# Attention scores of three key tiles taken as increments on the tile before, in one PSUM bank pair

### What does this kernel compute?

```python
# x: (8, 512, 128); 16 heads of 64
x = x + layernorm(attention(layernorm(x)))
x = x + layernorm(experts(layernorm(x)))      # 8 experts, each token goes to one

# attention, per batch element and head
q, k, v = split(xn @ w_qkv)
q, k = rope(q), rope(k)                       # the first token is left as it is
dots = q @ k.T * SCALE                        # (512 queries, 512 keys), SCALE = 1/8
attn = softmax(dots)
out = attn @ v
```

### Which lines change?

The product with `negm` is issued for key tile 0 alone, as the first of the group. Tiles 1 to 3 no longer start the banks anew: they add to what is in them the products of the queries with the difference between this key tile and the tile before. GpSimd takes these differences in place in `qk` (three subtractions of 128 x 128 per pair, last tile first), after the rounding for the maxima. ScalarE rounds the 384 columns of differences into `qk_hi` over the rounded keys, once the four products for the maxima of that pair are done, and VectorE takes `qk_lo` after that.

```diff
+            def differ(j):
+
+                pool.wait_ge(hi_done, j + 1)
+                for kt in range(KT - 1, 0, -1):
+                    here, there = (qk[:, j % 2, 1, i * P:(i + 1) * P] for i in (kt, kt - 1))
+                    ins = g.tensor_tensor(here, here, there, ALU.subtract)
+                ins.then_inc(dk_left, 1)
...
             add_rope(1)
+            differ(0)
...
+            differ(1)
             add_rope(2)
...
+                if 0 <= n + 2 < PAIRS:
+                    differ(n + 2)
                 if 0 <= n + LEAD < PAIRS:
                     add_rope(n + LEAD)
...
+            def round_dk(j):
+                act.wait_ge(dk_left, j + 1)
+                act.wait_ge(max_mm, 4 * j + 4)
+                a.activation(qk_hi[:, j % 3, 1, P:N], qk[:, j % 2, 1, P:N], ACT.Copy).then_inc(dk_done, 1)
...
+                if 0 <= n + 1 < PAIRS:
+                    round_dk(n + 1)
                 if 0 <= n + 2 < PAIRS:
                     round_qk(n + 2)
...
             def low_qk(j):
-                dve.wait_ge(hi_done, j + 1)
+                dve.wait_ge(dk_done, j + 1)
...
                 hi, lo = qk_hi[:, n % 3], qk_lo[:, n % 2]
+                if kt == 0:
+                    for h in range(2):
+                        t_.matmul(st_ps[:, h, :], ones_r[halves(h), :], negm[halves(h), n % 2, :], start=True, stop=False)
                 for h in range(2):
-                    t_.matmul(st_ps[:, h, :], lo[halves(h), 1, ks], hi[halves(h), 0, :], start=True, stop=False)
+                    t_.matmul(st_ps[:, h, :], lo[halves(h), 1, ks], hi[halves(h), 0, :], start=False, stop=False, skip_group_check=kt > 0)
                 for h in range(2):
-                    t_.matmul(st_ps[:, h, :], hi[halves(h), 1, ks], lo[halves(h), 0, :], start=False, stop=False)
+                    t_.matmul(st_ps[:, h, :], hi[halves(h), 1, ks], lo[halves(h), 0, :], start=False, stop=False, skip_group_check=kt > 0)
                 for h in range(2):
-                    t_.matmul(st_ps[:, h, :], hi[halves(h), 1, ks], hi[halves(h), 0, :], start=False, stop=False)
-                for h in range(2):
-                    ins = t_.matmul(st_ps[:, h, :], ones_r[halves(h), :], negm[halves(h), n % 2, :], start=False, stop=True)
+                    ins = t_.matmul(st_ps[:, h, :], hi[halves(h), 1, ks], hi[halves(h), 0, :], start=False, stop=True, skip_group_check=kt > 0)
                 ins.then_inc(st_mm, 1)
```

More of the change, by code:

```diff
@@ L268, in sandwich_program @@
         hi_done = sem("hi_done")
+        dk_left = sem("dk_left")
+        dk_done = sem("dk_done")
         lo_done = sem("lo_done")
@@ L824, in _ @@
             copy_v(7)
+            round_dk(0)
             high_weights(2)
```

### What does the profiler show before the change?

One profiled execution on the slowest core, in us unless ns is written; L12 is line 12 of the kernel. 1 busy time (PEld: TensorE's weight loads), 2 busy tenths in 40 slices (PEclk: granted clock), 3 DMA queues, 4 the chain that ended last, 5 costly groups with the idle time before them and its releaser, 6 DMA issues.

```text
span 1081.6 us, 19102 instructions
## 1 busy us (share of the span) xinstructions
PE 1018.9 (94%) x5997; PEld 567.1 (52%) x5997; DVE 716.9 (66%) x1295; ACT 603.2 (56%) x956; POOL 709.9 (66%) x507
## 2 busy tenths in 40 slices
PE   4799999999999999999999999999999999977895
PEld 3455555545555554555555554555555544447795
DVE  4766666666767676667667676667675877347774
ACT  5356555665566655665566545665556445536563
POOL 5556655585687657776678557865766577646664
PEclk9899999999999999999999999999999999999998
DMA  4334334443464335334543354344533463576773
GB/s 146 88 103 126 101 107 136 114 119 102 138 198 122 106 104 158 112 107 129 157 121 104 96 139 138 112 119 122 152 97 107 124 195 115 154 206 190 200 219 84
DMA packets 116968, 142.46 MB, mean 132 GB/s; under 512 B 40182, under 2 KB 92154, under 8 KB 116872
## 3 DMA queue, kind: packets, MB, share of 16 engines
q1 hardware_dynamic: 113576, 132.79, 43.8%
q0 software_dynamic: 3296, 8.46, 2.1%
HBM read 44.56 MB, written 63.52 MB: 100 GB/s over the span
## 4 chain that ended last, share of the span: by engine, by line
PE 73%; POOL 7%; issue 5%; ACT 5%; SPq 4%; DVE 3%; DMA 3%; POOLq 0%; DVEq 0%; ACTq 0%
PE bank L1263 19%; PE st_ps L1246 9%; PE bank L1287 5%; PE bank L1278 5%; PE mx_ps L1223 5%; PE st_ps L1248 5%; PE st_ps L1250 5%; PE st_ps L1252 5%; PE bank L1188 2%; PE bank L1190 2%; POOL rows L604 2%; PE bank L1189 2%; ACT probs L745 2%; POOL qk L558 2%; PE bank L1214 2%
## 5 line engine op out<-in xcount | busy, mean ns | idle before, releaser
L954 DVE TENSOR_REDUCE mxp<-mx_ps 128x2 fp32r<-128x1024 f32 x254 | 310.7, 1223 | 250.7 <-PE mx_ps L1223 250.3
L563 POOL TENSOR_TENSOR psums<-probs 128x1024 f32<-128x1024 f32 x128 | 309.5, 2418 | 192.3 <-PE bank L1278 170.7
L745 ACT ACTIVATE probs<-st_ps 128x1024 f32<-128x1024 f32 x256 | 261.9, 1023 | 280.6 <-PE st_ps L1252 280.4
L1263 PE MATMUL bank<-probs,vals 128*64 128x512 f32 x1024 | 248.1, 605 | 0.0
L558 POOL TENSOR_TENSOR qk<-rope_c,rope_w 128x1024 f32<-128x1024 f32 x64 | 152.6, 2384 | 15.6 <-DMA rope_w<-rope_s 15.4
L1246 PE MATMUL st_ps<-qk_hi,qk_lo 64*128 64x512 f32 x512 | 128.1, 497 | 8.9 <-ACT probs L745 8.8
L1246 PEld LDWEIGHTS st_ps<-qk_hi,qk_lo 64*128 64x128 f32 x512 | 47.8, 183 | 143.3 <-issue 126.8
L570 POOL TENSOR_TENSOR onorm<-osb,rden 128x512 f32<-128x512 f32 x63 | 83.2, 1321 | 58.4 <-PE bank L1287 58.1
L1263 PEld LDWEIGHTS bank<-probs,vals 128*64 128x64 f32 x1024 | 62.2, 136 | 110.1 <-issue 103.6
L1223 PE MATMUL mx_ps<-qk_hi 64*128 64x512 f32 x508 | 101.5, 395 | 9.9 <-ACT qk_hi L733 6.5
L940 DVE TENSOR_TENSOR rope_s<-bank,cs 128x512 f32<-128x512 f32 x126 | 86.3, 685 | 29.6 <-PE bank L1190 26.4
(11 more groups left out here) (193 smaller groups left out, 1442.9 us busy)
## 6 DMA issues: line engine op xcount, KB each, us to landing
rows<-fill SPq DMA_DIRECT2D x271, 194.0 KB, 2.7
rope_w<-rope_s SPq DMA_DIRECT2D x256, 128.0 KB, 2.3
rden<-rden_row SPq DMA_DIRECT2D x126, 128.0 KB
vals<-in_w1x SPq DMA_DIRECT2D x39, 259.0 KB, 3.1
rows_in<-rows SPq DMA_DIRECT2D x39, 194.0 KB, 3.0
xraw<-in_x SPq DMA_DIRECT2D x8, 256.0 KB, 3.3
xq<-in_x SPq DMA_DIRECT2D x8, 256.0 KB, 3.6
w2s<-in_w2t SPq DMA_DIRECT2D x8, 256.0 KB, 4.0
```

Of the source, the lines that this page charges most:

```text
L563: g.tensor_tensor(psums[:, half, :, :], probs[:, n % 2, 2 * half, :, :], probs[:, n % 2, 2 * half + 1, :, :], ALU.add).then_inc(pool_sum, 1)
L745: a.activation(probs[:, n % 2, kt, :, :], st_ps[:, :, :], ACT.Exp, scale=SCALE).then_inc(exp_done, 1)
L954: v.tensor_reduce(mxp[:, j % 2, qt, 0:P:DH], ps[:, :, :], AX.X, ALU.max).then_inc(max_read, 1)
L1263: ins = t_.matmul(o_ps[halves(h), :], vals[:, b % 2, kt, c0:c0 + DH], probs[:, n % 2, kt, h, :], start=(kt == 0), stop=(kt == KT - 1))
```

### How fast was the old version?

| What | Value |
| --- | --- |
| median of 3 runs | 1082.79 us (1082.45 to 1086.17) |
| profiled execution, its own time | 1083.36 us |
| span of its trace | 1081.6 us |
| TensorE busy (matmul) | 1018.9 us, 94% |
| VectorE busy | 716.9 us, 66% |
| GpSimd busy | 709.9 us, 66% |
| ScalarE busy | 603.2 us, 56% |
| TensorE busy from 80 to 500 us | 417.51 of 420 us, granted clock 1.00 |
| GpSimd, ScalarE busy in the same stretch | 285.24 and 243.11 us |
| chain of work that ended last | PE 73%, POOL 7%, issue 5%, ACT 5% |

### What happened to the run time?

The kernel now needs 2.6% more time.

The changed kernel takes 1113.32 us (median of 4 runs, 1111.04 to 1118.67) against 1084.18 us for the kernel before (4 runs, 1082.45 to 1086.17). The ratio is 1.0261, 95% interval 1.0234 to 1.0288: slower by 2.6%. The span of the profiled execution is 1116.9 us.

What follows compares the result with a forecast made beforehand. The prediction took TensorE to bound the attention, busy for 417.51 of 420 us. Saving 44 us would alone give 1039 us; with some 10 us given back it forecast 1049 us, range 1036 to 1070 us.

Steps and rivals of the forecast that it cites:

- The price of the products left out: On TensorE in the attention, a couple of products was to cost 0.23 us, from neighbouring starts, not its 0.39 us duration.
- 44 us off the path that sets the end: On TensorE, leaving out three couples of products in each of 64 pairs was to save 44 us, alone giving 1039 us.
- On engines with room: Added work, 1.6 us a pair on GpSimd and about 0.5 us rounding on ScalarE, was to fit where engines have room.
- I give back some 10 us: In pairs where GpSimd also scatters rows or takes roots, subtractions delay the RoPE addition, ScalarE and the next exponential: 10 us.
- The rival named for a slower kernel: Later RoPE addition and extra rounding hold ScalarE's next exponential 1 us every pair: 64 us lost, 1103 us; chance of slower 0.07.

### Why was the prediction wrong?

The main cause of the outcome is the three subtractions of a pair on GpSimd. The changed kernel takes 1113.3 us with them and 1060.3 without them, 53 us; added alone to the kernel before, at the same place, they cost 31 us (1117.5 against 1086.3). Their work is small, 1.3 us a pair where nothing holds them. What they cost is mainly that the operations behind them on GpSimd come 1.3 us later, in pairs where others depend on that moment: put into GpSimd's idle time, the same subtractions cost 19 us and not 53.

- **The price of the products left out was right.** Reading 0.23 us for a couple from the distance of two starts, and not 0.39 from a duration, is borne out: pairs limited by TensorE became 0.67 us shorter, three times that.
- **"44 us off the path that sets the end" was too much.** With the subtractions left out the kernel gained 26 us. TensorE's 417.5 busy of 420 us made me count every pair. But in pairs 4 to 6 of a batch element other waits take most of the gain: 15.20 us became 14.97, 14.38 became 14.17, 13.60 became 13.54. The last batch element and the experts gained nothing (241.3 against 238.7 us from the 57th pair on); one pair there took 17.9 us instead of 13.2, because VectorE's operation for `qk_lo` was held up behind a GpSimd addition (3.33 us instead of 1.19). That run still has the extra rounding on ScalarE, so how much of the missing 18 us is due to it stays open.
- **"On engines with room" is the step that failed.** The prediction let the subtractions cost nothing where GpSimd has idle time. The size of their work was right, 1.6 us forecast for three and 1.3 measured. The room was in the wrong place: GpSimd's idle 4.25 us lie ahead of the addition of probabilities, and the subtractions were put behind it. Moved into that idle time, the same subtractions left 1079.5 us, 34 us less.
- **"I give back some 10 us" for crowded pairs had the mechanism and missed the size.** After the scatter, the later RoPE addition held ScalarE's rounding, and TensorE sat idle for 2.38 us. I counted half of 1.6 us for two or three such pairs in each of eight batch elements, which is 13 to 19 us and not the 10 I wrote; the fourth pair of a batch element lost 2.84 us and the seventh 1.21, on top of the 0.67 that they should have gained.
- **Two costs were not in the sum at all.** The first is the hold between VectorE and GpSimd: with GpSimd's additions later, VectorE's `qk_lo` in the second pair began 0.13 us behind one and took 3.35 us instead of 1.19, and that pair lost 4.41 us, the most of all. With the RoPE addition and its rounding put back to their old places, `qk_lo` was still held (3.33 us) in five of the six batch elements from the third on, and this pair took 15.77 us or more; in the sixth it was not held, and the pair took 13.19. So the hold by itself is worth 2.6 us there. The trace before showed the same hold, in an operation on 128 x 4 numbers that took 2.19 us, and I did not read it. The second is TensorE's clock: after such idle time it ran at the 1.2 GHz level for some us, and a group of eight products took 3.68 us instead of 1.94. Over 80 to 980 us some 23 us of full clock were not granted, against 5 in the changed kernel without the subtractions; before, both stretches read 1.00.
- **The rival named for a slower kernel was near in time by luck.** The later RoPE addition and ScalarE's extra rounding were to hold ScalarE by 1 us in every pair, 64 us lost, for 1103 us. The later addition did hold ScalarE, but in the fourth and seventh pairs. Every pair has the extra rounding, and three of eight lose; with the rounding kept and the subtractions gone the kernel is faster than before, 1060.3 us.

### What carries over to other kernels?

An engine with a third of its time idle is no free place: ask where in its order the idle time lies and who waits for what stands behind the new work. Before moving work to GpSimd, look in the trace for short VectorE operations of unusual length, and measure by how little VectorE's operations with two SBUF inputs start ahead of GpSimd's; 0.95 us was the whole margin here, against 1.3 us of new work. When TensorE is the limit, price each new wait with the slower clock that may follow it, not with its own length alone.

### What was not expected of the hardware?

A VectorE cast of 128 x 4 numbers took 2.07 us instead of 0.17 because a GpSimd addition was running; the profile counts the hold as busy time, so VectorE's busy sum grew from 716.9 to 759.8 us with 1295 instructions in both kernels. The hold goes both ways: three GpSimd subtractions that take 1.30 us took 2.27 us while VectorE ran the held `qk_lo`. And the lower clock set in behind idle times of TensorE as short as 1.56 us, but not behind each of them. In the changed kernel the second pair has the same idle time of 1.56 us at 533 and at 657 us; over the 8 us behind it the granted clock reads 1.00 the first time and 0.79 the second. The kernel before with the subtractions alone lost 31 us with a granted clock that reads 1.00 in both stretches from 80 to 980 us: it fell there for a short time only, behind two of its idle times of about 1.6 to 1.75 us.
